# A chunked gated-delta kernel: T in a buffer of its own and sent before the next chunk's last gram groups, single buffers for the small tiles, all four gram groups ahead of the first U product

## What was changed

`tf` and `tt` get memory of their own; `tf` holds one half of T at a time, so each half is turned, rounded and split before the next. The waits that guarded the shared memory go. T is turned and split between the second and the third gram group, and its first blocks are issued right behind the gram blocks of the fourth. The gram blocks `gk`, and `kj`, `rr16`, `uc` and `ot`, have one buffer in place of two: the gram blocks of a group are issued only after the gram products of the group before, and the keys of group r are turned only after S and O of group r-1 (before, one group ahead). TensorE transposes `h1` before the first gram group; one MLP product stands between gram groups; the fourth MLP product moves behind the first U product, and later MLP products, their ScalarE and VectorE parts, the lane transpose of the gram matrix and the norm of chunk c+2 are moved in the order as well.

```diff
         vt = sb("vt", [P, 2, G4, KT, P])
         kk = sb("kk", [P, 2, KT, B * C])
         kraw, ksq = kk[:, 0], kk[:, 1]
-        tf = kk[:, :, :, :].rearrange("p w g n -> p (w g n)").rearrange("p (l i) -> p l i", i=C)
+        tf = sb("tf", [P, LN // LQ, C])
         sdk, rnk = sb("sdk", [P, KT, G4 * 2 * Q4]), sb("rnk", [P, KT, G4 * 2 * Q4])
         ku = KT * BG
-        gk = sb("gk", [P, 2, HH, 2, ku, Q4, C], F16)
+        gk = sb("gk", [P, HH, 2, ku, Q4, C], F16)
         beta_f = ksq[:, 0, :]
         beta_t = ksq[:, 1, :].rearrange("p (b t) -> p b t", b=B)
...
         gram = regI[:, 2 * part:3 * part].rearrange("p (i l) -> p i l", i=C)
-        tt = regI[:, 2 * part:3 * part].bitcast(F16).rearrange("p (r z l i) -> p z r l i", r=G4, z=2, i=C)
+        tt = sb("tt", [P, G4, 2, UN, C], F16)
         tblk = sb("tblk", [P, 2, UN, Q4, C], F16)
         pblk = regI[:, 3 * part:4 * part].bitcast(F16).rearrange("p (z u q i) -> p z u q i", z=2, q=Q4, i=C)
         kqb = sb("kqb", [P, 2, 2, ku, Q4, C], F16)
-        kj = sb("kj", [P, 2, 2, ku, C], F16)
+        kj = sb("kj", [P, 2, ku, C], F16)
         kjb = sb("kjb", [P, 2, ku, Q4, C], F16)
...
-        rr16 = sb("rr16", [P, 2, 2, ku, C], F16)
-        uc = sb("uc", [P, 2, 2, ku, C], F16)
-        ot = sb("ot", [P, 2, ku, C])
+        rr16 = sb("rr16", [P, 2, ku, C], F16)
+        uc = sb("uc", [P, 2, ku, C], F16)
+        ot = sb("ot", [P, ku, C])
...
         def sp_gram_blocks(sp, a, k, r):
             if r == 0:
                 sp.wait_ge(kn_split, a + 1)
-            if r >= 2:
-                sp.wait_ge(*ra.on_filled(f"G{r - 2}{KT - 1}", a))
+            else:
+                sp.wait_ge(*ra.on_filled(f"G{r - 1}{KT - 1}", a))
             for q in range(Q4):
                 for hh in range(HH):
                     hp = slice(q * C + hh * E, q * C + (hh + 1) * E)
-                    sp.dma_start(gk[hp, r % 2, hh, :, :, q, :].rearrange("p z u t -> p (z u) t"),
+                    sp.dma_start(gk[hp, hh, :, :, q, :].rearrange("p z u t -> p (z u) t"),
                                  kq[hp, k, r, 0, :, :, :].rearrange("p z g (b t) -> p (z g b) t", t=C)
-                                 ).then_inc(gk_loaded[r % 2], 16)
+                                 ).then_inc(gk_loaded, 16)
 
...
                 sp_load_a(sp, c + 2)
             if a:
                 sp_gram_blocks(sp, c + 1, 1 - k, 0)
-                sp_gram_blocks(sp, c + 1, 1 - k, 1)
             if o:
                 sp_store(sp, c - 2, k)
             if a:
-                sp_gram_blocks(sp, c + 1, 1 - k, 2)
+                sp_gram_blocks(sp, c + 1, 1 - k, 1)
             if o:
                 sp_stored(sp, c - 2)
             if load:
                 sp_load_d(sp, c, k)
+            if a:
+                sp_gram_blocks(sp, c + 1, 1 - k, 2)
             if a:
                 sp_gram_blocks(sp, c + 1, 1 - k, 3)
             sp_t_blocks(sp, c, 0)
@@ -355,7 +356,6 @@
                 sp_kq_blocks(sp, c, k, r)
                 sp_t_blocks(sp, c, r)
                 sp_pk_blocks(sp, c, k, r)
-
...
                 pe_out_proj(pe, c - 1, 1)
+                pe_turn_d(pe, c - 1, "h1", hs1_ready)
             if a:
                 pe_gram(pe, c + 1, 1 - k, 0)
             if d:
-                pe_turn_d(pe, c - 1, "h1", hs1_ready)
+                pe_w1(pe, c - 1, 0, [0])
             if a:
                 pe_gram(pe, c + 1, 1 - k, 1)
             if d:
-                pe_w1(pe, c - 1, 0, [0])
+                pe_w1(pe, c - 1, 0, [1])
             if a:
                 pe_gram(pe, c + 1, 1 - k, 2)
             if d:
-                pe_w1(pe, c - 1, 0, [1])
+                pe_w1(pe, c - 1, 0, [2])
             if a:
                 pe_gram(pe, c + 1, 1 - k, 3)
-            if d:
-                pe_w1(pe, c - 1, 0, [2, 3])
             pe_u(pe, c, 0)
+            if d:
+                pe_w1(pe, c - 1, 0, [3])
+            pe_s_and_o(pe, c, 0)
+            pe_ks(pe, c, 1)
             if d:
                 pe_w2(pe, c - 1, 0, 0, 0)
                 pe_w2(pe, c - 1, 0, 0, 1)
-            pe_s_and_o(pe, c, 0)
-            pe_ks(pe, c, 1)
+            pe_u(pe, c, 1)
             if d:
                 pe_w2(pe, c - 1, 0, 1, 0)
                 pe_w2(pe, c - 1, 0, 1, 1)
-            pe_u(pe, c, 1)
-            if d:
-                pe_w1(pe, c - 1, 1, [0, 1])
             pe_s_and_o(pe, c, 1)
             pe_ks(pe, c, 2)
             if d:
+                pe_w1(pe, c - 1, 1, [0, 1])
+            pe_u(pe, c, 2)
+            if d:
                 pe_w1(pe, c - 1, 1, [2, 3])
-            pe_u(pe, c, 2)
-            if d:
-                pe_w2(pe, c - 1, 1, 0, 0)
             pe_s_and_o(pe, c, 2)
             pe_ks(pe, c, 3)
             if d:
+                pe_w2(pe, c - 1, 1, 0, 0)
                 pe_w2(pe, c - 1, 1, 0, 1)
             pe_u(pe, c, 3)
...
         def act_keys(act, a):
             act.wait_ge(kn_split, a)
-            act.wait_ge(tl_split, floor0(a - 1) * LQ)
...
         def act_gram(act, a, r):
             act.wait_ge(lanes_ready, a)
-            act.wait_ge(tblk_loaded, floor0(a - 1) * G4 * 16 * Q4)
...
         def act_t(act, c):
+            act.wait_ge(tblk_loaded, c * G4 * 16 * Q4)
             for h in range(LQ):
                 act.wait_ge(t_turned, c * LQ + h + 1)
-                act.wait_ge(lanes_ready, last_lanes(c))
-                ls = slice(h * lanes_of, (h + 1) * lanes_of)
                 rs = slice(h * RH, (h + 1) * RH)
-                nc.scalar.activation(tt[:, 0, rs, :, :], tf[:, ls, :].rearrange("p (r l) i -> p r l i", r=RH), ACT.Copy).then_inc(th_split, 1)
+                nc.scalar.activation(tt[:, rs, 0, :, :], tf[:, :, :].rearrange("p (r l) i -> p r l i", r=RH),
+                                     ACT.Copy).then_inc(th_split, 1)
...
                 act_squares(act, c - 1)
             if a:
                 act_tanh(act, c + 1)
+            if d:
+                act_turned_d(act, c - 1, "h1")
+            if a:
                 act_gram(act, c + 1, 0)
-            if d:
-                act_turned_d(act, c - 1, "h1")
-            if a:
                 act_p_high(act, c + 1, 1 - k, 0)
+            if d:
+                act_gelu(act, c - 1, 0, [0])
+            if a:
                 act_gram(act, c + 1, 1)
-            if d:
-                act_gelu(act, c - 1, 0, [0])
-            if a:
                 act_p_high(act, c + 1, 1 - k, 1)
+            if d:
+                act_gelu(act, c - 1, 0, [1])
+            act_t(act, c)
+            if a:
                 act_gram(act, c + 1, 2)
-            if d:
-                act_gelu(act, c - 1, 0, [1])
-            if a:
                 act_p_high(act, c + 1, 1 - k, 2)
+            if d:
+                act_gelu(act, c - 1, 0, [2])
+            if a:
                 act_gram(act, c + 1, 3)
-            if d:
-                act_gelu(act, c - 1, 0, [2])
-            if a:
                 act_p_high(act, c + 1, 1 - k, 3)
+            act_u(act, c, 0)
             if d:
                 act_gelu(act, c - 1, 0, [3])
-            act_t(act, c)
-            act_u(act, c, 0)
             act_r(act, c, 1)
             act_o(act, c, 0, d)
             act_u(act, c, 1)
-            if d:
-                act_gelu(act, c - 1, 1, [0])
             act_r(act, c, 2)
             if a:
                 act_state(act, c + 1, 0)
             act_o(act, c, 1, d)
             if d:
-                act_gelu(act, c - 1, 1, [1])
+                act_gelu(act, c - 1, 1, [0, 1])
             act_u(act, c, 2)
-            if d:
-                act_gelu(act, c - 1, 1, [2])
             if t:
                 act_norm1(act, c + 2)
+                act_norm2(act, c + 2)
+            if d:
+                act_gelu(act, c - 1, 1, [2])
             act_r(act, c, 3)
-            if t:
-                act_norm2(act, c + 2)
             act_o(act, c, 2, d)
             if d:
                 act_gelu(act, c - 1, 1, [3])
...
-        def dve_t_turn(dve, c):
+        def dve_t(dve, c):
 
             dve.wait_ge(inv_ready, c + 1)
-            dve.wait_ge(beta_ready, last_lanes(c))
             for h in range(LQ):
-                V.transpose(tf[:, h * lanes_of:(h + 1) * lanes_of, :].rearrange("p l i -> p i l"),
-                            tl[:, :, h, :]).then_inc(t_turned, 1)
-
-        def dve_t(dve, c):
-            for h in range(LQ):
+                V.transpose(tf[:, :, :].rearrange("p l i -> p i l"), tl[:, :, h, :]).then_inc(t_turned, 1)
                 dve.wait_ge(t_turned, c * LQ + h + 1)
                 dve.wait_ge(th_split, c * LQ + h + 1)
-                ls = slice(h * lanes_of, (h + 1) * lanes_of)
                 rs = slice(h * RH, (h + 1) * RH)
-                V.tensor_tensor(tt[:, 1, rs, :, :], tf[:, ls, :].rearrange("p (r l) i -> p r l i", r=RH),
-                                tt[:, 0, rs, :, :], ALU.subtract).then_inc(tl_split, 1)
```

(93 more changed lines are left out.)

9 lines of the change are left out of this document (4 added, 5 removed).

## What the kernel has to compute

```python
def gdn_attention(x, wq, bq, wk, bk, wv, bv, wbeta, bbeta, wo, bo):   # 16 sequences, 512 steps, 16 heads of 16
    q, k, v = (x @ w + b for w, b in ((wq, bq), (wk, bk), (wv, bv)))  # split into heads
    k = k / (norm(k) + 1e-06)
    beta = sigmoid(x @ wbeta + bbeta)
    def _step(Sm, inputs):
        q_t, k_t, v_t, beta_t = inputs
        delta = v_t - einsum('bhde,bhe->bhd', Sm, k_t)
        Sm = Sm + beta_t[..., None] * einsum('bhd,bhe->bhde', delta, k_t)
        return (Sm, einsum('bhde,bhe->bhd', Sm, q_t))
    ...
def attn(x):                      # x is layernorm(input)
    x = gdn_attention(rmsnorm(x)) + x
    return gelu(rmsnorm(x) @ w1 + b1) @ w2 + b2 + x
x = x + attn(layernorm(x))
x = x + ffn(layernorm(x))         # one 256x256 product with a small correction
```

## The kernel as it stood

| | before |
|---|---|
| median of 3 runs | 2148.25 us (2144.64 to 2153.39) |
| the profiled execution: its time, its span | 2156.97 us, 2155.2 us |
| granted clock of TensorE, mean | 0.759 |
| busy PE / weight loads / DVE / ACT / POOL | 64% / 48% / 49% / 36% / 53% |
| chain that ended last | PE 34%, SyncE's queue 26%, DVE 16%, ACT 7%, DMA 6%, POOL 3% |

### Its profile

One profiled execution on the slowest core, in us unless ns is written; L12 is line 12 of the kernel. 1 busy time (PEld: TensorE's weight loads), 2 busy tenths in 40 slices (PEclk: granted clock), 3 DMA queues, 4 the chain that ended last, 5 costly groups with the idle time before them and its releaser, 6 DMA issues.

```text
span 2155.2 us, 48427 instructions
## 1 busy us (share of the span) xinstructions
PE 1379.3 (64%) x19430; PEld 1031.4 (48%) x19430; DVE 1047.9 (49%) x1817; ACT 774.6 (36%) x1622; POOL 1143.7 (53%) x1208
## 2 busy tenths in 40 slices
PE   3525668575675756658675675756668575765677
PEld 1314455454544454455544554445455554544465
DVE  4444544454545545454454555545544464554433
ACT  3322424233252433424234253334424244352323
POOL 3589391744819266291743919266291754819200
PEclk8565778777787777778777788777778777786779
DMA  4215253332524334253332534234252332425240
GB/s 107 31 15 61 27 56 51 41 42 41 53 48 51 40 45 46 40 58 50 40 44 35 57 48 51 35 46 54 37 58 41 47 47 42 51 38 55 42 51 20
DMA packets 1106306, 99.22 MB, mean 46 GB/s; under 512 B 1078803, under 2 KB 1105814, under 8 KB 1106070
## 3 DMA queue, kind: packets, MB, share of 16 engines
q1 hardware_dynamic: 1106070, 95.95, 36.1%
HBM read 20.34 MB, written 8.39 MB: 13 GB/s over the span
## 4 chain that ended last, share of the span: by engine, by line
PE 34%; SPq 26%; DVE 16%; issue 7%; ACT 7%; DMA 6%; POOL 3%; DVEq 0%; ACTq 0%; POOLq 0%
PE ps L263 28%; SPq L283 14%; SPq L290 3%; DVE regI L1002 3%; DVE xa L900 3%; DMA kqb<-kq 3%; SPq L308 2%; DMA tblk<-regI 2%; SPq L312 2%; SPq L300 2%; DVE kk L993 2%; DVE regI L986 2%; DVE gg L1074 2%; DMA gk<-kq 1%; PE ps L404 1%
## 5 line engine op out<-in xcount | busy, mean ns | idle before, releaser
L1248 POOL TENSOR_TENSOR regI<-regI,prod 128x62 f32<-128x62 f32 (+15 forms) x496 | 456.8, 921 | 38.9
L1244 POOL TENSOR_TENSOR prod<-regI 128x62 f32<-128x62 f32 (+15 forms) x496 | 428.2, 863 | 38.9
L1203 POOL TENSOR_TENSOR pt<-ptmp,pt 128x512 f16<-128x512 f32 x60 | 69.3, 1154 | 537.2 <-ACT pt L699 537.2
L263 PE MATMUL ps<-w,gg 128*128 128x256 f16 x1536 | 239.8, 324 | 140.8 <-DVE gg L1074 139.8
L263 PEld LDWEIGHTS ps<-w,gg 128*128 128x128 f16 x1536 | 167.8, 114 | 199.2 <-DVE gg L1074 141.6
L263 PE MATMUL ps<-kq,gk 128*128 128x64 f16 x3072 | 142.2, 220 | 180.0 <-DMA gk<-kq 180.0
L263 PE MATMUL ps<-hd,w 128*128 128x256 f16 x1536 | 245.1, 329 | 17.4 <-ACT gg L780 15.7
L1210 POOL TENSOR_TENSOR gg<-ge,gg 128x512 f16<-128x512 f32 x64 | 73.9, 1154 | 330.7 <-ACT gg L780 330.7
L263 PE MATMUL ps<-rr,tblk 128*128 128x16 f16 x3072 | 91.1, 173 | 239.5 <-DMA tblk<-regI 237.0
L263 PEld LDWEIGHTS ps<-kq,gk 128*128 128x128 f16 x3072 | 133.1, 116 | 197.6 <-issue 118.5
L263 PEld LDWEIGHTS ps<-rr,tblk 128*128 128x128 f16 x3072 | 90.4, 102 | 248.5 <-DMA tblk<-regI 244.9
(11 more groups left out here) (143 smaller groups left out, 2565.7 us busy)
## 6 DMA issues: line engine op xcount, KB each, us to landing
kqb<-kq SPq DMA_DIRECT2D x256, 64.0 KB, 3.1
regI<-pt SPq DMA_DIRECT2D x256, 64.0 KB, 2.7
tblk<-regI SPq DMA_DIRECT2D x256, 64.0 KB, 3.1
xa<-in_L_attn_x_dram SPq DMA_DIRECT2D x64, 128.0 KB, 2.9
xd<-in_L_attn_x_dram SPq DMA_DIRECT2D x64, 128.0 KB, 2.7
gk<-kq SPq DMA_DIRECT2D x512, 16.0 KB, 2.1
kjb<-kj SPq DMA_DIRECT2D x256, 32.0 KB, 2.3
out_dram<-xd SPq DMA_DIRECT2D x64, 128.0 KB, 2.2
```

The source lines that it names most:

```text
L263: ins = nc.tensor.matmul(out_, lh(a), rh(b), start=first and n == 0, stop=last and n == 2, skip_group_check=skip)
L1203: nc.gpsimd.tensor_tensor(pt[:, k, r, 1, :, :], ptmp[:, :, :, :].rearrange("p g u i -> p (g u) i"), pt[:, k, r, 0, :, :], ALU.subtract).th ...
L1244: g.tensor_tensor(tmp, al[:, j + 1:C, :, j:j + 1].to_broadcast(shape), tl[:, j:j + 1, :, 0:cols].to_broadcast(shape), ALU.mult).then_inc(p ...
L1248: last = g.tensor_tensor(dst, dst, tmp, ALU.subtract)
```

## A guess before measuring

No engine was full; TensorE's waits for T (237 us) and the gelu's low part (140 us) were targeted. 6 + 2 - 6 + 5 gave about 7 us per chunk, 98 over 14; 65 taken: 2083 us, range 2010 to 2160.

## On the chip

Change in run time: +0.65%.

The changed kernel took 2166.72 us (median of 20 runs, 2154.19 to 2185.85), the kernel before 2153.11 us in 20 runs (2144.64 to 2162.18). The ratio is 1.0065, with a 95% interval of 1.0042 to 1.0088: a slowdown that is clear of the noise but well under 2%, where 2083 us had been forecast. The profiled execution happens to be the fastest of the 20 (2154.19 us, span 2152.5 us, granted clock 0.760). So the two profiles, 2155.2 and 2152.5 us, show a kernel whose work was moved about a great deal and whose span hardly changed.

A forecast was written before the change was run, and what follows sets the result against it.

The forecast's parts named there:

- the wait for T: Before each chunk's first U product, TensorE idles 13.9 us; taking T off that path saves 6 us, not 14.
- the shorter MLP product behind it: Behind each chunk's first U product, one MLP product about 2 us shorter than the two that stood there.
- The gram period: Single gram blocks make a serial chain: 5.2 us issue, 2.1 landing, 2.7 products, about 10.4 us per group with signals.
- the late keys: Each later group's keys transpose comes some 3 us later in SyncE's queue, twice on the path: 6 us per chunk given back.
- the gelu's low part: Before the last MLP products; standing ahead of the norm, it was estimated to return 5 of its 8.7 us per chunk.
- the sum: Per chunk, 6 + 2 - 6 + 5, about 7 us less; some 98 us over 14 chunks.
- The third that the prediction took off its 98 us: Over 14 chunks, only two thirds of some 98 us was taken, 65 us, as new waits will eat some.
- the range: Whole-kernel time between 2010 and 2160 us around the predicted 2083 us.
- The prediction's way to the other side: Serial gram chain and late keys cost 4 us more each per chunk, leaving chunks 1 us longer: 2165 us; slower 0.17.

The follow-up runs named there:

- the first experiments: Four runs: early keys back, then old MLP order back, on the changed kernel; late keys, then serial grams, on the kernel before: 2069.31, 2222.91, 2217.96, 2264.36 us.
- the last two experiments: Changed kernel with second gram buffer back, then with early keys back too, low parts of w1 and w2 left out: 2017.52 and 1917.06 us.

## Review

### Why the prediction was wrong

**The main cause of the measured outcome.** What T's own memory and the new order bring is large, and the second buffers given up for that memory cost slightly more. With the second gram buffer and the second keys buffer both put back, the kernel took 1917.06 us, 11.0% less than the kernel before. Giving up the gram buffer costs 6.9 points of that (with it alone put back: 2017.52 us, ratio 0.9378). Giving up the keys buffer costs 4.9 points (with it alone put back: 2069.31 us, ratio 0.9575). The changed kernel pays both and lands at 2166.72 us, +0.65%. The two runs with a second gram buffer make room for it by leaving out the low fp16 parts of the MLP's weights and reading the high parts twice. They have the same 19430 matmuls, but their values are not the reference's. The gram buffer's gain stands before the first U product (8.8 of 9.1 us per chunk), away from most of the MLP. How the 11% divide between T's memory and the new order is not shown.

**Right: the wait for T, and what is left of it.** The prediction said that each chunk would win only 6 of the 14 us that TensorE waits for T, because a gram group with one buffer costs issue plus landing plus products. TensorE's wait for T fell from 237.0 to 28.8 us over the span. The first U product (T by residual) came 6.5 us earlier, and the shorter MLP product behind it gave 2.5 us where 2 was said. The gram period was 9.5 us where 10.4 was said. In the lines of the changed kernel the issue takes 5.2 us, and from its end to the next gram product it is 1.6 us (1152.63 to 1154.21), since the 2.1 us of landing are counted from the issue of each DMA. That 6 and 6.5 agree so well is partly luck: the forecast put the U product 44.2 us after the chunk's beta product (1178.5 less 1134.3) and the mean came out at 42.0, but the forecast was held against one chunk in which it had been 50.3, where the mean before was 48.5.

**Right in size: the late keys.** The prediction charged 6 us per chunk for turning each group's keys only after S and O (state and output) of the group before. With the early keys put back, the three stretches between S and O of groups 0 and 3 were 6.1 us shorter together (1.7, 3.5 and 0.8), and the period 5.1 us. TensorE's wait for `pblk` fell in that run from 76.3 to 16.9 us over the span; it had been 18.3 us in the kernel before. From the kernel before to the changed one the first two stretches grew by only 4.3 us (+4.9 and -0.6), since the products were moved at the same time. The way they cost was as told: the 0.7 us transpose stands behind the residual's split, and `kjb`, `pblk` and the next group's `kqb` stand behind it in SyncE's queue. The chain of the changed kernel, in order of time (start us, us, what; L312 issues `pblk`, which lies in `regI`):

```profile
1056.54 0.78 PE ps L263 x24
...
1058.25 1.13 DVE rr L1004
1059.38 0.63 DVE kj L1010
...
1065.37 0.67 SPq L312
...
1068.27 3.68 DMA kqb<-kq
...
1072.00 0.83 PE ps L263 x24
```

From one KS product (keys by state) to the next it is 15.5 us, 12 of them the issue of DMAs and one landing; beyond the 0.78 us of the product itself, TensorE sets none of it.

**Wrong: the gelu's low part, now ahead of the norm, "returns 5 of its 8.7 us per chunk".** This is the term of the sum that failed: the stretch where TensorE waited for it, from S and O of group 2 to those of group 3, is only 0.4 us shorter (19.4 instead of 19.9). The wait itself went, 10.0 to 1.6 us per chunk there. TensorE in one chunk before and one after:

```profile
1230.76 2.74 PE L263 MATMUL ps<-w,gg 128*128 128x256 f16 x12 [10.56 <-DVE gg L1074]
...
1236.51 1.48 PE L263 MATMUL ps<-w,gg 128*128 128x256 f16 x12
```

```profile
1217.54 0.82 PE L263 MATMUL ps<-sp,kqb 128*128 128x32 f16 x24 [2.47 <-DMA kqb<-kq]
...
1218.83 2.74 PE L263 MATMUL ps<-w,gg 128*128 128x256 f16 x12
1222.97 1.48 PE L263 MATMUL ps<-w,gg 128*128 128x256 f16 x12 [1.40 <-DVE gg L1064]
...
1228.89 1.12 PE L369 MATMUL ps<-ident,xa 128*128 128x128 f32 x4 [1.65 <-DVE xa L895]
...
1230.47 2.74 PE L263 MATMUL ps<-w,gg 128*128 128x256 f16 x12
```

Three things took its place. One MLP product more stands in the stretch (three of `w,gg` where there were two), and TensorE is busy for 13.9 us of it instead of 9.9. Group 3's KS product starts 2.2 us after S and O of group 2 instead of at once, since its blocks stand in SyncE's queue behind `kjb` and `pblk` of group 2; with the early keys put back this is still 1.9 us, so it is the queue more than the keys. And TensorE waits 1.5 us for the norm of chunk c+2, which the change puts behind the gelu (19.2 to 40.2 us over the span). Since products were moved from stretch to stretch, the three between S and O of groups 0 and 3 are better taken together. With the early keys put back they take 45.7 us, against 48.0 in the kernel before: the new order with the gelu earlier returns 2.2 us there, not 5. The prediction did not ask what ends next in the same stretch.

**Missing from the sum: the chunk's end and the opening.** From S and O of group 3 to the next chunk it is 3.7 us longer (27.6 instead of 23.9). TensorE is busy for 23.7 us of it instead of 21.2, with the same products, beside a mean granted clock of 0.75 instead of 0.83; and the wait for VectorE's normalised rows rose from 26.7 to 47.2 us over the span, 1.3 us per chunk. With the early keys put back this stretch stayed at 28.1 us, so it is not the keys' doing. With TensorE's MLP products and the fourth gelu put back in their old order (2222.91 us in all) it was 24.4 us and the wait 30.4 us, so it goes with that order. Whether by the order itself, or because VectorE had time to catch up during the longer waits of that run, was not tried. The opening was not in the sum either: the first gram groups stand there with nothing beside them. Four of them take 31.5 us instead of 19.8, most of the 15.9 us that are lost once. The prediction multiplied a chunk's saving by 14 and did not walk through the first turn.

**The sum, with what was measured:** by stretches, -6.5 to the U product, -2.5 to S and O of group 0, +4.3 to group 2, -0.4 to group 3 and +3.7 at the end give -1.4 us per chunk, where -7 was forecast. 14 chunks and the opening give -4 us, and the two profiles differ by -2.7. The third that the prediction took off its 98 us "as new waits will eat some" had no row behind it, and was too little.

**The rest goes with the clock, and its cause is open.** Between the medians the changed kernel is 13.6 us slower, while its profiled run, the fastest of the 20, has a span 2.7 us shorter. Its 20 runs have mean granted clocks from 0.730 to 0.760, and their times follow them: 2154.19 us at 0.760, 2185.85 us at 0.730, about 1.2 us for each 0.001 by a straight line. Their mean clock is 0.748; 7 runs of the kernel before, made beside the first experiments, had a mean of 0.757, at which that line gives the changed kernel 2157 us beside the 2161 us that they took on average; 7 more, made beside the last two experiments, had 0.760, where the line gives 2153 us beside 2154. So at equal clock the two are about equal. Why the changed kernel's clock is lower on average is not shown. A busier TensorE does not by itself go with a lower clock: with both buffers put back (and the MLP's low parts left out) it was busy for 73% of the span and the profiled clock was 0.787.

**One thing the range lacked.** The prediction's way to the other side, that the serial grams and the late keys cost 4 us more each, ended at 2165 us (1 us per chunk over its 14 chunks gives 2162), and the kernel took 2166.72. The time came out so by luck, for another reason: the gram groups took 9.5 us where 10.4 was charged and the late keys 6.1 us between the groups where 6 was, and it was the gelu's saving, the chunk's end and the opening that were wrong.

The Trainium skill ("Trainium Kernel Development and Optimization", Best Practices) says to double-buffer for performance, to overlap DMA with compute. The runs agree, and give the price of not doing so here: 149 us for a gram buffer of 8 KB per partition and 105 us for a keys buffer of 1 KB per partition (points times 2153 us).

The Trainium skill ("DMA: Bandwidth & Descriptors", Anatomy of one DMA) puts a fixed cost of about 2.0 us on a DMA, on the path from GpSimd. The 16 KB gram blocks of this trace, issued by SyncE and not by GpSimd, took 2.1 us to landing, close to it. By the page that part would not shrink with smaller blocks, which no run here shows; the 64 KB blocks of `kqb` took 3.1 us.

### What to carry to other kernels

Before a second buffer is given up, write its cycle down: issue, landing and use now follow each other, and the cost is that sum less the period before, once per use, wherever nothing else fills the gap; a small buffer can cost nearly as much as a large one if a serial DMA queue stands behind it (4.9 and 6.9 points here, for 1 and 8 KB per partition). When a change swaps memory between buffers, price each side by a run in which the other side is free, even at the cost of left-out work: here one side was worth about 11% and the other took it all. A wait that disappears is worth only what the next wait in that stretch leaves, so for each stretch name the wait that ends second, and walk through the first turn of the loop as well.

### What the runs showed of the hardware

- The profiled run can be an end of its distribution. The changed kernel's 20 runs spread over 1.5%, and the time followed the mean granted clock of TensorE (0.730 to 0.760), which was not the same for two runs of one program.
- The same number of matmuls, 19430, took 1379.3 us of busy time before and 1447.6 us after, at mean granted clocks of 0.759 and 0.760 over the span, and 1402.3 us in the run with both buffers put back. The chunk's end shows it in one place: the same products there were busy for 21.2 us at a granted clock of 0.83 and for 23.7 us at 0.75. Busy time of TensorE tells of the granted clock in the stretch where the products stand as well as of the work.
